# Stacked expert weights, a position bias with pre-summed blocks, and row maxima eleven steps ahead in an eight-core hybrid kernel

## What was changed

- The position bias: before, offsets d = 0, 1, -1, ... 7, -7 have one product each; those with d > 0 (later blocks) all use the same constant matrix. After, eight products for d = 0 and the earlier blocks, and one for all later blocks, of that matrix with sums of later values that POOL makes (four instructions at step 12).
- The hidden layer of the experts: before, 16 products of 33 rows and 4 columns per group of images; after, one product for all the biases and four that take four experts each, with weights stacked in 128 rows and an input that is zero outside the own expert's quarter. The transpose ahead of it takes 128 columns, and VectorE makes the masked copies. Group 1 has one PSUM bank and one copy for it in place of four.
- LEAD is 11 in place of 12, and in the window before the first scores POOL shifts the next image's parts earlier in its order.
- The places of the expert choice in the last stages of b are others: the picks come later in the stage, the hidden product at step 0 in place of 6, cO, cU and cS0 earlier, cX after cS0.

```diff
-M_PLACE = {0: ("out",), 1: ("cG",), 6: ("cL0", "cH"), 7: ("o0",), 8: ("cL1",),
-           9: ("xlT", "cO"), 10: ("o1",), 11: ("qkv0",), 13: ("qkv1",), 14: ("cX", "cU"), 15: ("pos0",), 16: ("pos1",),
-           17: ("pos2", "cS0"), 18: ("pos3",), 19: ("cP",), 20: ("nT",), 21: ("cQ", "uT"), 22: ("cT", "cD", "cS1")}
+M_PLACE = {0: ("out", "cH"), 1: ("cG",), 6: ("cL0",), 7: ("o0",), 8: ("cL1",),
+           9: ("xlT", "cO"), 10: ("o1",), 11: ("qkv0",), 13: ("qkv1",), 14: ("cU",), 15: ("pos0",), 16: ("pos1",),
+           17: ("pos2", "cS0", "cX"), 18: ("pos3",), 20: ("nT", "cP"), 21: ("uT", "cQ"), 22: ("cT", "cD", "cS1")}
...
-    def multiply_hidden(self, pe, at, experts):
-        for e in experts:
-            ins = pe.matmul(at[:, e * G:(e + 1) * G], self.w1[:, e, :], self.pooledT[:, :, e], start=True, stop=True,
+    def multiply_hidden(self, pe, at):
+
+        pe.wait_ge(self.masks_made, 4)
+        pe.matmul(at[:, 0:NE * G], self.w1_bias[:, :], self.one_of[:, :, :].rearrange("p e b -> p (e b)"), start=True,
+                  stop=False, skip_group_check=True)
+        for k in range(NE // 4):
+            ins = pe.matmul(at[:, 4 * k * G:4 * (k + 1) * G].rearrange("p (e b) -> p e b", b=G), self.w1[:, k, :],
+                            self.pooledT[:, :, 4 * k:4 * k + 4].rearrange("p b e -> p e b"), start=False, stop=True,
                             skip_group_check=True)
...
+        dve.tensor_tensor(self.stacked[:, :, :], over(self.pooled[:, :], 4), mid(self.quarter[:, :], C),
+                          ALU.mult).then_inc(self.pooled_made, 1)
...
+        PARTS_OF_POSITIONS = ((0, 1), (2, 3), (4, 5, 6, 7), ())
...
+                def add_behind():
+
+                    v = qkv[:, st.place("next", 2), 2, :, :]
+                    pool.wait_ge(qkv_made, 2 * nx + 2)
+                    wait(pool, m_made, 0 if nx == 0 else M_INDEX[st.ref - 1, "pos"] + 1)
+                    pool.tensor_copy(behind[:, J - 2, :], v[:, J - 1, :]).then_inc(behind_step, 1)
+                    pool.tensor_tensor(behind[:, 0:J - 2, :], v[:, 1:J - 1, :], v[:, 2:J, :], ALU.add).then_inc(behind_step, 1)
+                    for n, k in enumerate((2, 4)):
+                        pool.wait_ge(behind_step, 4 * nx + 2 + n)
+                        pool.tensor_tensor(behind[:, 0:J - 1 - k, :], behind[:, 0:J - 1 - k, :], behind[:, k:J - 1, :],
+                                           ALU.add).then_inc(behind_step, 1)
...
-                    order = [0] + [s * d for d in range(1, J) for s in (1, -1)]
-                    for d in order[4 * part:4 * part + 4]:
-                        x0 = LATER - P * d if d <= 0 else 0
-                        n0, m0, count = max(0, -d), max(0, d), J - abs(d)
-                        ins = pe.matmul(at[:, n0 * C:(n0 + count) * C], rel[:, x0:x0 + P],
-                                        v[:, m0:m0 + count, :].rearrange("p j c -> p (j c)"), start=(d == 0),
-                                        stop=(d == order[-1]), skip_group_check=True)
+                    for d in PARTS_OF_POSITIONS[part]:
+                        x0, n0 = LATER + P * d, d
+                        pe.matmul(at[:, n0 * C:J * C], rel[:, x0:x0 + P],
+                                  v[:, 0:J - d, :].rearrange("p j c -> p (j c)"), start=(d == 0),
+                                  stop=False, skip_group_check=True)
+                    if part == 3:
+                        pe.wait_ge(behind_step, 4 * nx + 4)
+                        ins = pe.matmul(at[:, 0:(J - 1) * C], rel[:, 0:P], behind[:, :, :].rearrange("p j c -> p (j c)"),
+                                        start=False, stop=True, skip_group_check=True)
...
                     if "second" in st.on:
-                        if n == 10:
+                        if n == 14:
                             choice.pick(dve, 0, range(3))
-                        if n == 12:
+                        if n == 18:
                             choice.pick(dve, 0, range(3, 5))
...
-CHOICE_MISC = {FIRST + 1: {1: ("cP",), 4: ("cQ",), 6: ("cD",), 14: ("cH0", "cH1", "cH2", "cH3")},
+CHOICE_MISC = {FIRST + 1: {1: ("cP",), 4: ("cQ",), 6: ("cD",), 8: ("cH",)},
...
-LEAD = 12
+LEAD = 11
...
-                    if win.w == FIRST + 1 and a == 15:
+                    if win.w == FIRST + 1 and a == 10:
```

More of the change, by code:

```diff
@@ L465 @@
 U = 2 * C
[L466 to L469, removed]
+M_USES = (("out", "past"), ("cH", "third"), ("cG", "older"),
+          ("cL0", "first"), ("o0", "prev"), ("cL1", "first"), ("xlT", "prep"), ("cO", "third"), ("o1", "prev"),
+          ("qkv0", "prep"), ("qkv1", "prep"), ("cU", "third"), ("pos", "next"), ("cS0", "third"), ("cX", "past late"),
+          ("nT", "prev"), ("cP", "second"), ("uT", "prev"), ("cQ", "second"), ("cT", "past early"), ("cD", "second"),
           ("cS1", "third"))
-M_PLACE = {0: ("out",), 1: ("cG",), 6: ("cL0", "cH"), 7: ("o0",), 8: ("cL1",),
-           9: ("xlT", "cO"), 10: ("o1",), 11: ("qkv0",), 13: ("qkv1",), 14: ("cX", "cU"), 15: ("pos0",), 16: ("pos1",),
-           17: ("pos2", "cS0"), 18: ("pos3",), 19: ("cP",), 20: ("nT",), 21: ("cQ", "uT"), 22: ("cT", "cD", "cS1")}
+M_PLACE = {0: ("out", "cH"), 1: ("cG",), 6: ("cL0",), 7: ("o0",), 8: ("cL1",),
+           9: ("xlT", "cO"), 10: ("o1",), 11: ("qkv0",), 13: ("qkv1",), 14: ("cU",), 15: ("pos0",), 16: ("pos1",),
+           17: ("pos2", "cS0", "cX"), 18: ("pos3",), 20: ("nT", "cP"), 21: ("uT", "cQ"), 22: ("cT", "cD", "cS1")}
 M_OTHERS = ("qkv0", "qkv1", "out", "cH")
@@ L666 @@
 class ExpertChoice:
-    N_CONST = 16 * (4 + 4)
+    N_CONST = 16 * (4 + 5)
     def __init__(self, nc, ctx, tokens, staging, hankel, ident):
@@ L682, in __init__ @@
         self.gate_b = sb("gate_b", [P, NE])
-        self.w1 = sb("w1", [C + 1, NE, HID])
+        self.w1 = sb("w1", [P, NE // 4, HID])
+        self.w1_bias = sb("w1_bias", [NE, HID])
+        self.one_of = sb("one_of", [NE, NE, G])
         self.w2 = sb("w2", [HID, NE, C])
@@ L686, in __init__ @@
         self.own = sb("own", [CHOICE_ROWS, G])
+        self.quarter = sb("quarter", [CHOICE_ROWS, 4])
         self.total = sb("total", [P, J])
@@ L708, in __init__ @@
         self.pooled = sb("pooled", [CHOICE_ROWS, C])
-        self.pooledT = sb("pooledT", [C + 1, G, NE])
+        self.stacked = sb("stacked", [CHOICE_ROWS, 4, C])
+        self.pooledT = sb("pooledT", [P, G, NE])
         self.hid = sb("hid", [HID, NE, G])
@@ L717, in __init__ @@
             sem("peak_made"), sem("expo_made"), sem("pick_step"), sem("picked_made"))
+        self.quarter_made, self.pool_step = sem("quarter_made"), sem("pool_step")
         self.pooled_made, self.hid_made = sem("pooled_made"), sem("hid_made")
@@ L724, in clear @@
         pool.wait_ge(self.cleared, 2)
-        pool.memset(self.pooledT[C:C + 1, :, :], 1.0).then_inc(self.cleared, 1)
+        pool.memset(self.one_of[:, :, :], 1.0).then_inc(self.cleared, 1)
         pool.wait_ge(self.cleared, 3)
@@ L732, in clear @@
                            pattern=[[NE, G]], channel_multiplier=-1).then_inc(self.masks_made, 1)
+        pool.affine_select(out=self.one_of[:, :, :], in_=self.one_of[:, :, :], compare_op=ALU.is_ge, fill=0.0, base=0,
+                           pattern=[[-1, NE], [0, G]], channel_multiplier=1).then_inc(self.masks_made, 1)
+        pool.wait_ge(self.masks_made, 3)
+        pool.affine_select(out=self.one_of[:, :, :], in_=self.one_of[:, :, :], compare_op=ALU.is_ge, fill=0.0, base=0,
+                           pattern=[[1, NE], [0, G]], channel_multiplier=-1).then_inc(self.masks_made, 1)
     def load(self, sp, t):
@@ L738, in load @@
         sp.dma_start(self.gate_b[:, :], t["L2_ffn_gate_b"].broadcast_to([P, NE])).then_inc(self.const_in, 16)
-        sp.dma_start(self.w1[:, :, :], t["L2_ffn_weight1"].rearrange("e d h -> d e h")).then_inc(self.const_in, 16)
+        sp.dma_start(self.w1[:, :, :], t["w1_stacked"]).then_inc(self.const_in, 16)
+        sp.dma_start(self.w1_bias[:, :], t["w1_bias"]).then_inc(self.const_in, 16)
         sp.dma_start(self.w2[:, :, :], t["L2_ffn_weight2"].rearrange("e h o -> h e o")[0:HID]).then_inc(self.const_in, 16)
@@ L809, in multiply @@
         elif name == "cD":
-            ins = pe.transpose(at[0:C, 0:CHOICE_ROWS], self.pooled[:, :], ident[0:CHOICE_ROWS, 0:CHOICE_ROWS])
+            ins = pe.transpose(at[:, 0:CHOICE_ROWS], self.stacked[:, :, :].rearrange("q r c -> q (r c)"),
+                               ident[0:CHOICE_ROWS, 0:CHOICE_ROWS])
         elif name == "cH":
-            ins = self.multiply_hidden(pe, at, range(NE))
+            ins = self.multiply_hidden(pe, at)
         elif name == "cO":
@@ L843, in take @@
         if name == "cD":
-            return dve.tensor_copy(self.pooledT[0:C, :, :].rearrange("c b e -> c (b e)"), at[0:C, 0:CHOICE_ROWS])
+            return dve.tensor_copy(self.pooledT[:, :, :].rearrange("p b e -> p (b e)"), at[:, 0:CHOICE_ROWS])
         if name == "cO":
@@ L852, in take, with take_hidden, make_quarter @@
```

(58 more changed lines are left out.)

## What the kernel has to compute

```python
# L2_attn (S = 1024): causal squared scores, SiLU, and a position bias
idx = S - 1 + jnp.arange(S)[None, :] - jnp.arange(S)[:, None]
rel = pos_w[idx]                       # pos_w has 1023 values here: indices past its end take the last
pos_attn = jnp.einsum('nm,bmd->bnd', rel, v)
# L2_ffn: 16 experts, each takes its 8 most likely tokens of an image and pools them
pooled = jnp.einsum('bked,bke->bed', gathered, topv)
h = jnp.concatenate([pooled.transpose(1, 0, 2), ones], axis=-1)
h = gelu(jnp.einsum('ebd,edh->ebh', h, weight1), approximate=False)   # d = 33, h = 128
h = jnp.concatenate([h, ones], axis=-1)
out = jnp.einsum('ebh,eho->ebo', h, weight2)                          # scattered back, times topv
# L3_attn: softmax attention, 4 heads of 8; L3_ffn: router and 8 experts, best two
scores = jnp.einsum('bhnd,bhmd->bhnm', q, k) * scale
att = jax.nn.softmax(scores, axis=-1)
out = jnp.einsum('bhnm,bhmd->bhnd', att, v)
```

## Where the time went without the edit

| | |
|---|---|
| median of 3 runs | 917.82 us (916.88 to 919.1) |
| the profiled execution | 919.25 us; span of its slowest core 917.7 us, cores 903.1 to 917.7 us |
| busy in the span | PE 729.0, DVE 650.9, ACT 578.7, POOL 462.4 us |
| 300 to 350 us (SiLU attention) | PE 42.58, DVE 36.69, ACT 45.49, POOL 35.92 us busy; granted clock 0.97 |
| 200 to 250 us (SiLU attention) | PE 45.62, DVE 35.29, ACT 42.31, POOL 38.10 us busy; granted clock 0.79 |
| 480 to 500 us (maxima before the first scores) | PE 19.49, DVE 16.29 us busy; granted clock 0.50 |
| 600 to 700 us (softmax attention) | PE 93.82, DVE 92.37, ACT 80.66, POOL 57.65 us busy; granted clock 1.00 |

### Profiler output for the unedited kernel

How to read it: one execution, slowest core, us unless ns; L and a number is a source line. 1 busy time by engine, 2 the same in 40 slices (tenths; PEclk the granted TensorE clock), 3 DMA queues, 4 the chain that set the end, 5 groups by cost and what they waited for, 6 DMA issues and landing times.

```text
span 917.7 us, 19378 instructions; the slowest of 8 cores (903.1 to 917.7 us)
## 1 busy us (share of the span) xinstructions
PE 729.0 (79%) x5436; PEld 296.9 (32%) x5436; DVE 650.9 (71%) x1217; ACT 578.7 (63%) x934; POOL 462.4 (50%) x678
## 2 busy tenths in 40 slices
PE   1339259799999898757479999999999999999863
PEld 1333133244354344227334333222222323232221
DVE  6446364986766774662477799999999999999314
ACT  1224138787879987950110678788888788777851
POOL 7330445767668676741535061747474744323331
PEclk9999567687889999975555799999999999999995
DMA  8700143220220220000012020302020203000100
GB/s 246 223 3 14 44 99 61 50 54 1 53 53 2 47 48 1 1 1 1 4 44 58 13 59 13 58 8 59 19 59 19 58 14 57 20 20 13 18 6 6
DMA packets 111777, 37.25 MB, mean 41 GB/s; under 512 B 105964, under 2 KB 108797, under 8 KB 111677
## 3 DMA queue, kind: packets, MB, share of 16 engines
q1 hardware_dynamic: 111083, 35.97, 17.4%
q10 hardware_dynamic: 594, 0.05, 0.0%
HBM read 12.94 MB, written 2.10 MB: 16 GB/s over the span
## 4 chain that ended last, share of the span: by engine, by line
PE 37%; DVE 8%; issue 4%; ACT 2%; POOL 1%; DVEq 0%; ACTq 0%; POOLq 0%
PE d_p_o L2186 11%; PE d_p_k L2208 9%; PE d_p_s L2171 7%; DVE d_peaks L2352 6%; PE d_p_s L2280 2%; PE d_p_s L2155 2%; PE d_p_s L2250 1%; PE d_p_k L2235 1%; ACT d_wt L2068 1%; PE d_p_s L2241 1%; PE d_p_k L828 1%; PE d_p_s L2258 0%; PE d_p_s L2268 0%; PE d_p_k L807 0%; POOL d_rstd L1977 0%
## 5 line engine op out<-in xcount | busy, mean ns | idle before, releaser
L2352 DVE TENSOR_REDUCE d_peaks<-d_p_k 128x1 f32<-128x512 f32 x512 | 321.8, 683 | 26.0 <-PE d_p_k L2208 24.0
L2068 ACT ACTIVATE d_wt<-d_p_s 128x512 f32<-128x512 f32 x512 | 274.9, 608 | 52.9 <-PE d_p_s L2171 50.0
L2208 PE MATMUL d_p_k<-d_qkT 64*128 64x512 bf16 x512 | 173.1, 400 | 14.5 <-DVE d_peaks L2352 11.3
L2171 PE MATMUL d_p_s<-d_qkT 64*128 64x512 bf16 x512 | 153.3, 384 | 1.6 <-ACT d_wt L2068 0.5
L1126 ACT ACTIVATE b_wt<-b_sq 128x2048 f32<-128x2048 f32 (+3 forms) x96 | 140.1, 1490 | 3.1 <-PE b_p_o L1208 2.8
L2186 PE MATMUL d_p_o<-d_wt,d_v_pad 128*32 128x512 f32 x1024 | 136.4, 606 | 0.8 <-ACT d_wt L2068 0.8
L1032 POOL TENSOR_TENSOR b_sq<-b_sq 128x1024 f32<-128x1024 f32 (+1 forms) x64 | 109.7, 1735 | 36.7 <-DVE b_sq L1360 36.7
L1110 ACT ACTIVATE b_sq<-b_p_s 128x1024 f32<-128x1024 f32 (+2 forms) x128 | 94.2, 764 | 45.3 <-PE b_p_s L1195 44.2
L1208 PE MATMUL b_p_o<-b_wt,b_v_pad 128*32 128x512 f32 (+3 forms) x768 | 93.2, 562 | 0.4 <-ACT b_wt L1126 0.4
L1360 DVE TENSOR_TENSOR b_sq<-b_p_s,bc_tri 128x1024 f32<-128x1024 f32 (+1 forms) x64 | 68.0, 1086 | 32.8 <-PE b_p_s L1195 32.3
L1195 PE MATMUL b_p_s<-b_qkT 64*128 64x512 bf16 (+3 forms) x384 | 67.5, 361 | 28.2 <-DVE b_sq L1360 22.4
(11 more groups left out here) (308 smaller groups left out, 1065.1 us busy)
## 6 DMA issues: line engine op xcount, KB each, us to landing
a_w<-in_L_conv_W SPq DMA_DIRECT2D x16, 512.0 KB, 13.9
a_xt<-in_x SPq DMA_DIRECT2D x4, 256.0 KB, 5.4
t<-a_rows SPq DMA_DIRECT2D x4, 256.0 KB, 2.7
b_x_in<-t SPq DMA_DIRECT2D x8, 128.0 KB, 2.8
out<-d_result SPq DMA_DIRECT2D x8, 128.0 KB, 2.5
bc_hankel<-in_pos_ext SPq DMA_DIRECT2D x1, 512.0 KB, 11.1
d_qkT<-d_parts SPq DMA_TRANSPOSE x32, 3.9
bias_whole<-in_b_late SPq DMA_DIRECT2D x1, 456.0 KB, 4.1
```

The source lines that it names most:

```text
L2068: act.activation(wt[:, (EXPS * o + n) % RING, :], tile(n)[:, :], ACT.Exp, scale=SCALE).then_inc(s_used, 1)
L2171: pe.matmul(seat(n)[:, :].rearrange("p (j t) -> p j t", t=P), qkT[rows, win.slot("own"), 1, kb, h // 2, :], qkT[rows, win.slot("own"), 0, ...
L2208: pe.matmul(free_bank((m, r))[:, :].rearrange("p (j t) -> p j t", t=P), qkT[rows, slot, 0, j, g, :], qkT[rows, slot, 1, half * J // 2:(hal ...
L2352: dve.tensor_reduce(peaks[:, n, r:r + 1], bank((m, r))[:, :], X, ALU.max).then_inc(k_used, 1)
```

## Timing with the edit

The edit cost 1.3% of the run time.

The changed kernel takes 927.22 us (median of 13 runs), beside 916.55 us for the kernel before on the same chips: a ratio of 1.0129, 95% interval 1.0108 to 1.015. It is 1.3% slower; 899.5 us was forecast. Ratios here leave out executions in which one die ran at a lower granted clock and over 1% longer, or which were over 1.5% above the fastest, so they can differ a little from the quotient of the medians.

The account below looks back on a forecast made before the run. The prediction took TensorE to bound most steps of the SiLU attention, with ScalarE close behind. Its gains of 7 + 6 + 4.5 + 1 = 18.5 us gave 899.5 us, with a range from 891 to 908 us.

Parts of the forecast that it names:

- a gain of 1 us: LEAD of 11: four maxima products leave the start, 2.3 us, and return in the last image's window at about 0.35 us each.
- the middle windows hold the same work: Softmax attention: LEAD of 11 moves four products from start to last window and leaves the windows between with equal work.
- The other side of the forecast: Softmax windows: maxima too late, some 3 us in each of 8 windows, position gain swallowed, about 925 us; slower: chance 0.04.
- an assumption on the position bias: SiLU attention, in the slower case: POOL's new sums in front of the squares swallow the position gain.
- The other three terms: Position bias 7 us, picks and normalisation overlapping with the shorter hidden product 6 us, second hidden product 4.5 us.
- TensorE bounds most steps: SiLU attention: TensorE sets most steps, ScalarE close behind, so half of 15 us freed TensorE work counts as time, 7 us.
- 6 us less: End of the SiLU attention: ten instructions in place of 32 take about 2 us, and the new order overlaps two chains.
- where 4.5 were forecast: Softmax attention: the second hidden product, 6.32 us at half clock in the chain itself, shrinks by about 4.5 us.

## Looking back

### Why the prediction was wrong

**The main cause is the one constant, LEAD: the row maxima are found 11 groups of scores ahead in place of 12.** With LEAD put back to 12 and all else changed, the kernel took 912.1 us, beside 919.7 us for the kernel before on the same chip (ratio 0.9922) and 927.2 us as changed (1.0129); with LEAD 11 alone in the kernel before it took 929.8 us beside 919.7. A window of the softmax attention, the stretch of 32 steps in which one image's scores are made, took 48.0 us with a lead of 12 and 50.3 us in the changed kernel. The prediction had taken LEAD for a gain of 1 us, by four products moved from the start to the end, and written that the middle windows hold the same work. They do, and the moved products cost about what it said: 1.7 us less ahead of the first exponential and 1.1 us more in the last window with scores, where 2.3 and 1.4 us were forecast. What failed is the step from the same work to the same time. A lead is also slack for what hangs on the maxima, and two things ran out of it:

- POOL's order. POOL splits the maxima into bf16 parts, for the low and the high half of an image's queries. The high half's maxima are now reduced by VectorE at step 10 of a window, behind the centring at step 9, and were reduced at step 8. POOL has the splitting of those maxima ahead of the squares that VectorE wants at step 11, so VectorE, which is busy 46.2 of 50 us there, waited for the squares seven times, 9.6 us in all. With the squares put ahead of the splitting, and nothing else changed, the window took 48.5 us and the kernel 917.6 us (ratio 0.9966).
- The transposition of the low half. Its maxima are split 7.1 us ahead of the window's end in place of 10.4, and the DMA behind it takes 5.2 us to land, so that TensorE stood up to 1.1 us ahead of a window's first score, 3.5 us in four windows. Without that transposition the window took 49.1 us and the kernel 924.1 us (ratio 1.0036). Without both waits it took 47.8 us.

With LEAD 11 there was something else: in the traces of the kernels with it, 33 of 40 cores had a stretch between 780 and 870 us in which the granted clock fell below 0.9, and 1 of 24 with LEAD 12. On the changed kernel's slowest core it was 0.78 and 0.88 for 20 us, and that window took 52.0 us. It was there on 6 of 8 cores with both waits taken away, too, and what sets it off stays open.

**The other side of the forecast was the right one, with too small a chance.** It named maxima that come too late, so that each window waits for its transposes behind POOL's work, 3 us in each of 8 windows, 925 us, and got 0.04 together with an assumption on the position bias that did not come true. Its waits for the transposes are real but the smaller part, and the wait for the squares was not in it. Its number was near by luck: 899.5 us, the 7 us of the position bias and 24 us of waits add up to 930.5 us. The rows for a count were to be had, and it would have come out tight: in the trace before, POOL began to split the low maxima at 688.3 us, the DMA began 1.6 us later, and the window ended at 698.7 us, by the start of POOL's next sum over the experts. Two steps of a window, at 48 us for 32 steps, are 3 us, which leaves 5.8 us for a landing that took 5.0 us at most. In the changed kernel landings took up to 6.3 us. The larger wait stood in the step numbers and in POOL's order.

**Without LEAD the forecast would have missed too.** The other three terms add up to 17.5 us, and with LEAD 12 the changed kernel gained 7.5 us on the kernel before (912.1 beside 919.7 us).

**The position bias: right in size, wrong in its reason.** 7 us were forecast, as half of the TensorE work freed. Alone in the kernel before it gave 6 us (ratio 0.9937, 0.9904 to 0.997). The products of an image went from 5.1 to 3.7 us, not to 3.2, and POOL's sums cost 2.7 us, not 2. The step "TensorE bounds most steps" holds only on cores with a reduced clock. On core 1, images that had taken 35.7 and 34.7 us at a granted clock of 0.79 took 32.2 and 32.9 us at 0.97, while core 3, which had kept more of its clock, went from 129.9 to 133.1 us for four images. The metric is the slowest core, and the gain is that it no longer stands out.

**The expert choice: right on the product, wrong on the wait, and then half lost.** The hidden product was forecast to go from 6.96 and 6.32 us to about 2 us, and went to 2.5 us. Before, 32 instructions of 4 columns took 6.96 us, 0.22 us each; after, eight of 16 columns took 1.89 us, 0.24 us each, both at half clock: the count of instructions was the cost, not their rows or columns. That agrees with the Trainium skill, "TensorE: Matmul & The Clock Gate", section "LDWEIGHTS (loading the stationary operand)", by which a weight load costs by its columns and not by its rows: the loads of 33 and of 128 rows took 0.33 us each in the two traces.

The new order was to let the picks and the last image's normalisation overlap, for 6 us less with the shorter product. TensorE's idle time did not go but moved: before it waited 6.74 us for the picks and 2.57 us for the normalised values, after 6.93 us for the normalised values and 1.42 us for the picks. So the overlap gave nothing beyond the shorter product's 4.5 us. From the end of the last image but one to the softmax attention's first centring it takes 45.2 us in the kernel before and 41.5 us in the changed one, 3.7 us less on their slowest cores; the means of all eight cores are 43.6 and 41.0 us. From there to the first exponential, with the second product in it, the changed kernel with LEAD 12 takes 60.2 us in place of 63.7 with the new bias alone, 3.5 us less where 4.5 were forecast.

Part of that was lost again. With LEAD 12 the first exponential comes 8.8 us earlier than with the new bias alone (493.1 us beside 501.9), but the last one only 4.3 us (877.3 beside 881.6), and the whole kernel is 1.6 us faster (912.1 beside 913.8, and the intervals overlap). From the first exponential to the second of POOL's sums over the experts it takes 100.8 us in place of 97.5. TensorE ran at half clock to 515 us in the kernel before and to 508 us in this one, so 15 us from the first exponential on fell into that state in place of 10, which fits but was not tested by itself. A later dip of the clock to 0.83 (800 to 810 us) came with one window that was 1.4 us longer.

In sum, by the traces of the kernel before and of the changed one: 14.6 us won up to the first exponential; then 7.7 us lost to the end of the second window, 8.4 us in the next four, 4.2 us in the one after, with the clock at 0.78 and 0.88 for 20 us in it, and 1.1 us in the last with scores, where the four moved products are: 21.4 us lost.

### What to carry to other kernels

How far ahead a result is made is slack for all that hangs on it: the reduction, the splitting, the DMA and its landing. Before shortening a lead, count the time from the last input of that chain to its first use, and for each engine that has a link of it, see what stands behind that link in program order. A link that begins to wait holds up work that has nothing to do with it. When a wait has gone from one row, look whether the next row has it now. And where the slowest core has a lower granted clock than the others, TensorE work taken away may bring it level with them and no further.

### What the runs showed of the hardware

- The granted clock in the SiLU attention differs between cores that run the same program: before, core 1 had 0.872 over the span and core 7 0.900. With the new position bias alone core 1 had 0.97 in place of 0.79 between 200 and 250 us, and the cores' spans, which had lain between 903.1 and 917.7 us, lay between 906.4 and 914.5 us.
- The lower clock of those cores went with the old position bias: 32 of the 38 executions of the kernel before on the chips of the runs had a core with a mean granted clock of 0.876 or less, and none of the 7 with the new bias alone had one below 0.895.
- Work that starts earlier need not end earlier by as much. In the changed kernel with LEAD 12 the first exponential of the softmax attention came 12 us earlier than before (493.1 us beside 505.2), but the rise to full clock moved only by 7 us, from 515 to 508 us.
- Between 780 and 870 us, where the kernels before and with the new bias alone are at 0.96 or more on all cores, the kernels with LEAD 11 show a dip of the granted clock: on 8 of 8 cores in the kernel before with LEAD 11 alone (0.67 to 0.83 in the lowest 10 us), on 7 of 8 in the changed kernel (0.74 to 0.83), on 8 without the low transposition, on 4 with the squares first and on 6 with both. With LEAD 12 in the changed kernel 1 of 8 has it. An earlier start of the scores is not enough for it: with the new bias alone they begin 3 us earlier and no core dips. What sets it off was not found.
